# The turned one-hots of a graph-attention walk: four comparisons on GpSimd in place of one on VectorE

## The chip, the core and the metric

The kernel runs on one core of one Trainium2 chip. The core has five engines with instruction streams of their own that meet only at semaphores: TensorE (PE), VectorE (DVE), ScalarE (ACT), GpSimd (POOL) and SyncE (SP). The metric is the device time of one execution in microseconds. Before the change the median of three runs is 6332.08 us (6326.62 to 6333.7).

## What is computed

Four layers of a graph network, each with an attention over 50,000 edges between 3125 nodes and a mixture of experts behind it. The change concerns the attentions of the first three layers. The first two layers hold one each, and the third holds two in a row:

```python
h = jnp.einsum('nd,dhf->nhf', x, W)
al_s = jnp.sum(h * a_src, axis=-1)
al_d = jnp.sum(h * a_dst, axis=-1)
logits = jax.nn.leaky_relu(al_s[src] + al_d[dst], NEG_SLOPE)
m = jax.ops.segment_max(logits, dst, num_segments=num_nodes)
e = jnp.exp(logits - m[dst])
z = jax.ops.segment_sum(e, dst, num_segments=num_nodes)
alpha = e / (z[dst] + 1e-16)
msg = h[src] * alpha[..., None]
out = jax.ops.segment_sum(msg, dst, num_segments=num_nodes)
```

The edges are sorted by their target `dst`; their sources `src` are random.

## The kernel before

`gat_edges` is one walk over all edges, and it runs four times: as `l_edges` in layers 0 and 1, as `l2a_edges` and as `l2b_edges` in layer 2. The edges are cut into 416 tiles of 128 edges. All targets of a tile lie in one block of 128 nodes. 16 tiles (`CK`) are a chunk and four tiles (`GR`) a group, so a walk has 26 chunks (`NCK`) of four groups (`NG4`). There is no scheduler: the order on each engine is the order in which the code writes it, and the waits are written by hand.

What each engine does for chunk c:

- **GpSimd** gathers the source rows, one indirect DMA for each tile (line 780), into `stage`, which has three chunk slots (`SL`). From the fourth chunk on, a group's gathers wait until VectorE has made the messages of that group three chunks back (`msg_built`), and for three further steps of the chunk behind that one.
- **SyncE** loads `rel_b` (line 801): the offset of each edge's target in its block, spread over all partitions, 2048 numbers in bf16 a chunk, in two slots. From the third chunk on it waits until the one-hots of two chunks back are made (`hotT_built`), since they free the slot.
- **VectorE** makes `hotT` (`nodes_hot`, line 829), the one-hots turned so that a partition is a target node and a column is an edge: one comparison of `rel_b` with the partition's number, 128x2048, bf16. There is one `hotT`, so it waits until TensorE has used the chunk before (`expanded`).
- **TensorE** multiplies `hotT` with the targets' share of the logit (`expand`, line 1053), 16 small matmuls into `ps_ad`, and says so by `expanded`.
- **VectorE** sums `ps_ad` (line 834), waits for the chunk's gathered rows, adds (`z`, line 837) and applies the leaky ReLU (`logits`); then come the steps of the maximum over a target's edges (`tile_ends`, `tile_tops`, `edge_maxima`, `exponents`), the messages (`weigh`, line 899, one for each group, two buffers) and the additions into `acc` (line 918).
- **ScalarE** makes the one-hots for the sums and the exponentials; **TensorE** sums the messages of a tile by them (`scatter`, line 1087). In the same walk both also compute edge terms for the last layer.

On VectorE one chunk's code makes the messages and additions of chunk c, the logits and maxima of chunk c + 1, and `hotT` of chunk c + 2, the last behind `exponents`. The loop over chunks is unrolled six times (`PER`). On TensorE a chunk's code ends with `expand` of chunk c + 2, which waits for that `hotT`.

Of the kernel before, what the change touches and what calls it, by code (L numbers as in the profile page):

```python
# [11 lines left out]
ALU = mybir.AluOpType  # L12
# [3 lines left out]
P = 128  # L16
# [33 lines left out]
NCK = STEPS // CK  # L50
GR = 4
# [67 lines left out]
def over_partitions(ap, n=P):  # L119

    return ap.partition_broadcast(n)
# [586 lines left out]
def gat_edges(nc, K, name, h_rows, adp, acc, loops, part):  # L708
# [3 lines left out]
    NG4 = CK // GR  # L712
    SUM0 = 16
    SL, PER = 3, 6
    assert (NCK - 2) % PER == 0 and PER % SL == 0 and PER % 2 == 0
    with Phase(nc, name) as ph:
        stage = ph.sb("stage", [P, SL, CK, RW])
        rel_b = ph.sb("rel_b", [P, 2, CK * P], BF16)
        hotT = ph.sb("hotT", [P, CK * P], BF16)
# [38 lines left out]
        rel_in = [ph.sem(f"rel_in{m}") for m in range(2)]  # L758
# [7 lines left out]
        with nc.Block() as block:  # L766
            @block.gpsimd
            def _(pool):
                for c in range(NCK):
                    for g in range(NG4):  # L770
                        if c >= SL:
                            pool.wait_ge(msg_built, NG4 * (c - SL) + g + 1)
                            if g == 1:
                                pool.wait_ge(lg_turned, c - SL + 2)
                            elif g == 2:
                                pool.wait_ge(ends_placed, c - SL + 2)
                            elif g == 3:
                                pool.wait_ge(inits_made, c - SL + 2)
                        for u in range(g * GR, (g + 1) * GR):
                            nc.gpsimd.indirect_dma_start(out=stage[:, c % SL, u, :], out_offset=None, in_=h_rows,  # L780
                                                         in_offset=bass.IndirectOffsetOnAxis(ap=K.src_t[:, c * CK + u:c * CK + u + 1], axis=0)).then_inc(gathered[c % SL], 16)

            @block.sync
            def _(sp):
                def head_view(buf, rows):
                    if len(head_tiles) > 1:
                        return buf[:, 1, 0:len(head_tiles), :], rows.rearrange("(u p) d -> p u d", p=P)
                    return buf[0:head_tiles[0], 1, 0, :], rows

                def store(c):  # L790
                    sp.wait_ge(e_kept, 2 * c + 3)
                    if c < 0:
                        frm, to = head_view(e_s, part.rows[part.head[0]:part.head[1], :])
                    else:
                        frm, to = e_s[:, c % 2], part.rows[part.edges(c), :].rearrange("(u p) d -> p u d", p=P)
                    sp.dma_start(to, frm).then_inc(e_stored[c % 2], 16)

                for c in range(NCK):
                    if c >= 2:
                        sp.wait_ge(hotT_built, c - 1)  # L800
                    sp.dma_start(rel_b[:, c % 2, :], over_partitions(K.rel_rows[c * CK:(c + 1) * CK, :].rearrange("s e -> (s e)"))).then_inc(rel_in[c % 2], 16)
                    if c == 0:
                        sp.dma_start(we[:], part.we.rearrange("(c p) f -> p c f", p=P)).then_inc(we_in, 16)
                        to, frm = head_view(ea, part.attr[part.head[0]:part.head[1], :])
                        sp.dma_start(to, frm).then_inc(ea_in[1], 16)
                    if c < NTERM:
                        if c >= 1:
                            sp.wait_ge(ea_turned, 2 * c - 1)
                        sp.dma_start(ea[:, c % 2], part.attr[part.edges(c), :].rearrange("(u p) d -> p u d", p=P)).then_inc(ea_in[c % 2], 16)
                    if 1 <= c < 2:  # L810
                        store(-1)
                    if 3 <= c < NTERM + 3:
                        store(c - 3)
                for c in range(NCK - 3, NTERM):
                    store(c)
                for m in range(2):
                    sp.wait_ge(e_stored[m], 16 * (NTERM // 2 + 1))

            @block.vector
            def _(dve):  # L820
                SEG2 = 2
                STEP = SEG2 + 2 + 2 + 2

                def nodes_hot(c, j, i):
                    m = i % 2
                    dve.wait_ge(rel_in[m], j * (PER // 2 * 16) + (i // 2 * 16 + 16))
                    if not (isinstance(c, int) and c == 0):
                        dve.wait_ge(expanded, c)
                    nc.vector.tensor_scalar(hotT[:], rel_b[:, m, :], K.row[:], None, ALU.is_equal).then_inc(hotT_built, 1)

                def logits(c, j, i):
                    m = i % 2
# [54 lines left out]
                def exponents(c, i):  # L887
                    m = i % 2
                    dve.wait_ge(max_turned, c + 1)
                    by_edge = maxT.rearrange("p (k h) -> p k h", h=HEADS)  # L890
                    if loops:
                        nc.vector.tensor_tensor(last_max[:, m], by_edge, bcast(K.last_t[:, bass.ds(c * CK, CK)], HEADS), ALU.mult)
                    nc.vector.tensor_tensor(x[:], lg[:, m], by_edge, ALU.subtract).then_inc(x_made, 1)

                def weigh(c, i, g):
                    if g == 0:
                        dve.wait_ge(p_made, c + 1)
                    dve.wait_ge(summed, c * CK + (GR * g + SUM0 - GR))
                    nc.vector.tensor_tensor(msg[:, g % 2, :, 0:HW].rearrange("p u (h c) -> p u h c", c=HC),  # L899
                                            stage[:, i % SL, g * GR:(g + 1) * GR, 0:HW].rearrange("p u (h c) -> p u h c", c=HC),  # L900
                                            bcast(ps_p[:, g * GR:(g + 1) * GR, :], HC), ALU.mult).then_inc(msg_built, 1)

                def rescale(c, blk):
                    dve.wait_ge(f_placed, c + 1)
                    dve.wait_ge(added, c * CK + GR)
                    to = acc[:, bass.ds(blk, 1), 0:HW].rearrange("p a (h c) -> p (a h) c", c=HC)
                    nc.vector.scalar_tensor_tensor(to, bcast(ps_f, HC), 1.0, to, ALU.add, ALU.mult).then_inc(scaled, 1)
# [14 lines left out]
                def chunk(c, j, i, after):  # L922
                    weigh(c, i, 0)
                    blks = block_ids(nc, mybir.EngineType.DVE, K, c)
                    rescale(c, blks[0])
                    if after >= 1:
                        logits(c + 1, j, i + 1)
                    for g, step in enumerate((tile_ends, tile_tops, edge_maxima)):
                        weigh(c, i, g + 1)
                        if after >= 1:  # L930
                            step(c + 1, i + 1, adds(c, g, blks))
                        else:
                            for u in range(GR):
                                adds(c, g, blks)(u)
                    if after >= 1:
                        exponents(c + 1, i + 1)
                    if after >= 2:
                        nodes_hot(c + 2, j, i + 2)
                    for u in range(GR):
                        adds(c, GR - 1, blks)(u)  # L940

# [1 line left out]
                nc.vector.memset(acc[:], 0.0).then_inc(cleared, 1)  # L943
                dve.wait_ge(cleared, 2)
                dve.sem_inc(added, GR)
                nodes_hot(0, 0, 0)
                logits(0, 0, 0)
                for step in (tile_ends, tile_tops, edge_maxima):
                    step(0, 0, lambda u: None)
                nodes_hot(1, 0, 1)  # L950
                exponents(0, 0)
                with dve.Fori(0, (NCK - 2) // PER) as j:
                    for i in range(PER):
# [76 lines left out]
            def _(pe):  # L1030
# [15 lines left out]
                    last.then_inc(e_made, 1)  # L1046

                def expand(c, m, blks):
                    pe.wait_ge(hotT_built, c + 1)
                    if not (isinstance(c, int) and c == 0):  # L1050
                        pe.wait_ge(lg_made, c)
                    for u in range(CK):
                        last = nc.tensor.matmul(ps_ad[:, u].rearrange("p j h -> p (j h)"), hotT[:, u * P:(u + 1) * P],
                                                adp[:, bass.ds(blks[u], 1)].rearrange("p a j h -> p (a j h)"), start=True, stop=True)
                    last.then_inc(expanded, 1)
# [82 lines left out]
def block_ids(nc, engine, K, c):  # L1138

    _, ids = nc.values_load_multi_w_load_instructions(K.blk_row[0:1, bass.ds(c * CK, CK)], engines=(engine,), min_val=0, max_val=NT,  # L1140
                                                            skip_runtime_bounds_check_because="edge_schedule counts the blocks that a step is past: 0 to NT whatever the edges are")
    return ids
# [2116 lines left out]
```

## Time and profile before

| | |
|---|---|
| median of three runs | 6332.08 us |
| the profiled execution's time | 6330.94 us |
| its span | 6329.2 us |
| busy share of the span: PE, PEld, DVE, ACT, POOL | 73%, 51%, 61%, 37%, 47% |
| the four walks together | 2124 us, POOL busy 1614.28 us, DVE 1632.53 us |

The busy shares are averages over stages that have different limits. The walks are a third of the span. In the stretches of the walks GpSimd's busy time leaves out the 0.30 us ahead of each gather, which the profile puts down to "issue": time in which the engine waited for nothing that the profile shows. In the rows, times are in microseconds from the span's start, "L780" is line 780 of the kernel, and what stands in square brackets is the idle time before an instruction and what ended it.

### The profile page before, as it was taken

What the parts mean: (1) busy time and instruction counts of PE and PEld (TensorE: products, weight loads), DVE (VectorE), ACT (ScalarE), POOL (GpSimd) and SP (SyncE); (2) the same over time, 40 slices, a digit from 0 to 9 for tenths busy, and PEclk for the clock granted to TensorE, in tenths of its full rate; (3) what the DMA queues carried; (4) which work ended last, traced back from release to release, by engine and by line L of the source; (5) the groups of instructions that cost most, each with busy time, mean ns of one, the idle gap of its engine ahead of it and who ended that gap; (6) DMA issues with size and microseconds to landing.
All of it is one profiled execution on the core that took longest, in us unless ns stands there. A gap on an engine that the chain in (4) does not pass through costs nothing. (4 is left out here: it accounts for less than half of the span.)

```text
span 6329.2 us, 80381 instructions
## 1 busy us (share of the span) xinstructions
PE 4633.7 (73%) x19379; PEld 3225.8 (51%) x19380; DVE 3880.1 (61%) x8350; ACT 2370.2 (37%) x5733; POOL 3005.7 (47%) x2942
## 2 busy tenths in 40 slices
PE   0688659638885768866887588879985555487999
PEld 0455436425554645544554444447863333366776
DVE  5587733358875358785877688861148887793111
ACT  0354412125552145443554355542202222472333
POOL 1577532447770067755775477740007776350000
PEclk9899859869997889987999699999996676796999
DMA  4455423235660055544555122210019999461000
GB/s 121 149 189 181 122 68 129 89 107 182 190 176 20 4 166 179 190 128 147 187 181 149 30 35 35 34 27 7 7 60 385 383 379 316 140 212 11 15 10 25
DMA packets 563285, 817.76 MB, mean 129 GB/s; under 512 B 108537, under 2 KB 441942, under 8 KB 562790
## 3 DMA queue, kind: packets, MB, share of 16 engines
q0 software_dynamic: 141088, 377.21, 20.8%
q1 hardware_dynamic: 397914, 425.15, 20.5%
q10 hardware_dynamic: 23952, 11.93, 0.7%
q8 instruction: 93, 1.52, 0.1%
q14 instruction: 238, 1.95, 0.1%
HBM read 656.93 MB, written 157.49 MB: 129 GB/s over the span
## 5 line engine op out<-in xcount | busy, mean ns | idle before, releaser
L780 POOL DMA_INDIRECT l_edges_stage<-l_h_rows,src_t x832 | 806.7, 970 | 355.7 <-issue 246.5
L2517 POOL DMA_INDIRECT l_edge_kv<-l_kv_rows,src_t x416 | 472.0, 1135 | 664.7 <-POOLq L2425 533.0
L2939 POOL DMA_INDIRECT l_gate_edges_srow<-l_gate_src_rows,l_gate_edges_idx x512 | 487.3, 952 | 221.3 <-issue 155.7
L1087 PE MATMUL l_edges_ps_sum<-l_edges_msg,l_edges_hot 128*128 128x264 f32 x1664 | 520.4, 445 | 89.7 <-DVE l_attn_acc L918 52.5
L2570 PE MATMUL l_edge_ps_q<-l_q_q,l_edge_hot 128*128 x832 | 347.2, 590 | 284.3 <-ACT l_edge_hot L2558 284.1
L3075 PE MATMUL l_gate_edges_ps<-l_gate_edges_wide,l_gate_edges_hot_lo 128*128 128x500 f32 x1024 | 449.0, 592 | 84.7 <-DVE l_gate_edges_wide L3001 82.6
L780 POOL DMA_INDIRECT l2a_edges_stage<-l2a_h_rows,src_t x416 | 404.0, 971 | 178.1 <-issue 124.7
L780 POOL DMA_INDIRECT l2b_edges_stage<-l2b_h_rows,src_t x416 | 403.6, 970 | 168.7 <-issue 123.1
L2570 PEld LDWEIGHTS l_edge_ps_q<-l_q_q,l_edge_hot 128*128 128x128 f32 x832 | 235.4, 296 | 395.7 <-issue 348.7
L1087 PEld LDWEIGHTS l_edges_ps_sum<-l_edges_msg,l_edges_hot 128*128 128x128 f32 x1664 | 301.3, 207 | 246.9 <-DVE l_attn_acc L918 165.7
L918 DVE TENSOR_TENSOR l_attn_acc<-l_attn_acc,l_edges_ps_sum 128x264 f32 x832 | 350.1, 421 | 80.6 <-DVE l_attn_acc L918 34.9
L2698 DVE SCALAR_TENSOR_TENSOR x<-l_experts_psb,l3f_g,x 128x256 f32<-128x256 f32 x200 | 96.8, 484 | 434.0 <-PE l_experts_psb L2729 434.0
L3075 PEld LDWEIGHTS l_gate_edges_ps<-l_gate_edges_wide,l_gate_edges_hot_lo 128*128 128x128 f32 x1024 | 191.2, 192 | 302.5 <-issue 266.6
L2767 ACT ACTIVATE l_experts_hT<-l_experts_psa,l_experts_sc_pair 128x320 f32<-128x320 f32 x320 | 195.3, 611 | 355.0 <-PE l_experts_psa L2720 334.5
L3001 DVE TENSOR_TENSOR l_gate_edges_wide<-l_gate_edges_hot_hi,l_gate_edges_val 128x500 f32<-128x500 f32 x512 | 305.5, 670 | 2.2
L1087 PE MATMUL l2a_edges_ps_sum<-l2a_edges_msg,l2a_edges_hot 128*128 128x272 f32 x832 | 261.0, 445 | 52.3 <-DVE l2a_sums_acc L918 23.8
L1087 PE MATMUL l2b_edges_ps_sum<-l2b_edges_msg,l2b_edges_hot 128*128 128x272 f32 x832 | 258.4, 442 | 51.6 <-DVE l_attn_acc L918 24.6
L899 DVE TENSOR_TENSOR l_edges_msg<-l_edges_stage,l_edges_ps_p 128x1056 f32<-128x1056 f32 x208 | 259.5, 1248 | 29.0 <-issue 28.1
L1045 PE MATMUL l_edges_ps_e<-l_edges_we,l_edges_eaT 128*128 128x256 f32 x768 | 217.7, 432 | 79.8 <-issue 79.8
L965 ACT ACTIVATE l_edges_hot<-col,nrel_t 128x128 f32<-128x128 f32 x832 | 263.9, 388 | 0.0
L1887 PE MATMUL l_experts_psb<-l_experts_w,l_experts_hT 128*128 128x256 f32 x1200 | 263.6, 379 | 0.0
L1925 ACT ACTIVATE l_experts_hT<-l_experts_psa,l_experts_b 128x320 f32<-128x320 f32 x240 | 124.9, 522 | 370.2 <-PE l_experts_psa L1877 370.2
(799 smaller groups left out, 10583.2 us busy)
## 6 DMA issues: line engine op xcount, KB each, us to landing
l_edge_e<-e_rows SPq DMA_DIRECT2D x416, 128.0 KB, 6.7
l_val_rows<-l_edge_vj SPq DMA_DIRECT2D x104, 512.0 KB, 10.3
l_agg_stage<-l_val_rows SPq DMA_DIRECT2D x52, 1024.0 KB, 5.3
l_edges_rel_b<-rel_rows SPq DMA_DIRECT2D x52, 512.0 KB, 7.1
l_edges_ea<-in_edge_attr SPq DMA_DIRECT2D x48, 512.0 KB, 4.8
e_rows<-l_edges_e_s SPq DMA_DIRECT2D x48, 512.0 KB, 5.9
l_experts_w<-in_L_ffn_w SPq DMA_DIRECT2D x32, 512.0 KB, 4.9
l_gate_edges_lo_b<-l_gate_edges_lo_rows SPq DMA_DIRECT2D x64, 256.0 KB, 3.2
```

What stands on the lines that cost most here:

```text
L780: nc.gpsimd.indirect_dma_start(out=stage[:, c % SL, u, :], out_offset=None, in_=h_rows, in_offset=bass.IndirectOffsetOnAxis(ap=K.src_t[:, ...
L899: nc.vector.tensor_tensor(msg[:, g % 2, :, 0:HW].rearrange("p u (h c) -> p u h c", c=HC), stage[:, i % SL, g * GR:(g + 1) * GR, 0:HW].rear ...
L918: nc.vector.tensor_tensor(to, to, ps_sum[u][:], ALU.add).then_inc(added, 1)
L965: ins = nc.scalar.activation(hot[:, g, u, :], K.col[:], ACT.Abs, bias=K.nrel_t[:, bass.ds(t, 1)])
L1045: last = nc.tensor.matmul(ps_e[0:n, u * D:(u + 1) * D], eaT[:, u, k, 0:n], we[:, k, :], start=(k == 0), stop=(k == DC - 1))
L1087: nc.tensor.matmul(ps_sum[u][:], hot[:, g, u, :], msg[:, g % 2, u, :], start=True, stop=True).then_inc(summed, 1)
L1887: last = nc.tensor.matmul(psb[(v * GT + t) % 2][:], hT[:, v % 2, f, t * P:(t + 1) * P], w2_s[:, a, f, :], start=(f == 0), stop=(f == FC - 1))
L2517: nc.gpsimd.indirect_dma_start(out=kv[:, m, u, :], out_offset=None, in_=kv_rows, in_offset=bass.IndirectOffsetOnAxis(ap=K.src_t[:, n * EB ...
L2570: last = nc.tensor.matmul(ps_q[2 * s + u // 2][:, u % 2, :], hot[:, s, u * P:(u + 1) * P], q[:, bass.ds(ids[n % 4 * EB + u], 1), :].rearra ...
L2939: nc.gpsimd.indirect_dma_start(out=srow[:, n % 4, u, :], out_offset=None, in_=src_rows, in_offset=bass.IndirectOffsetOnAxis(ap=idx[:, n * ...
L3001: nc.vector.tensor_tensor(wide[:, s, u], bcast(hot_hi[:, n % 3, u, :], GV), val[s][:, u, :].unsqueeze(1).to_broadcast([P, NT, GV]), ALU.mu ...
L3075: nc.tensor.matmul(flat, hot_lo[:, n % 2, u, :], wide[:, n % 2, u].rearrange("p t f -> p (t f)"), start=False, stop=False).then_inc(summed, 1)
```

## The change

`nodes_hot` leaves VectorE's code and goes to GpSimd's. The comparison of a chunk is cut into four of 128x512, one ahead of each group of gathers: the ones of chunk c - 1 stand among the gathers of chunk c, and those of the last chunk behind all gathers. `hotT_built` is counted by the comparison, so SyncE and TensorE wait for four times the count.

```diff
@@ gpsimd
+                def nodes_hot(c, g):
+                    if g == 0:
+                        pool.wait_ge(rel_in[c % 2], 16 * (c // 2 + 1))
+                        if c:
+                            pool.wait_ge(expanded, c)
+                    part = slice(g * GR * P, (g + 1) * GR * P)
+                    nc.gpsimd.tensor_scalar(hotT[:, part], rel_b[:, c % 2, part], K.row[:], None, ALU.is_equal).then_inc(hotT_built, 1)
+
                 for c in range(NCK):
                     for g in range(NG4):
+                        if c >= 1:
+                            nodes_hot(c - 1, g)
                         if c >= SL:
                             pool.wait_ge(msg_built, NG4 * (c - SL) + g + 1)
...
+                for g in range(NG4):
+                    nodes_hot(NCK - 1, g)
@@ sync
-                        sp.wait_ge(hotT_built, c - 1)
+                        sp.wait_ge(hotT_built, NG4 * (c - 1))
@@ vector
-                def nodes_hot(c, j, i):
-                    m = i % 2
-                    dve.wait_ge(rel_in[m], j * (PER // 2 * 16) + (i // 2 * 16 + 16))
-                    if not (isinstance(c, int) and c == 0):
-                        dve.wait_ge(expanded, c)
-                    nc.vector.tensor_scalar(hotT[:], rel_b[:, m, :], K.row[:], None, ALU.is_equal).then_inc(hotT_built, 1)
-
...
-                    if after >= 2:
-                        nodes_hot(c + 2, j, i + 2)
...
-                nodes_hot(0, 0, 0)
...
-                nodes_hot(1, 0, 1)
@@ tensor
-                    pe.wait_ge(hotT_built, c + 1)
+                    pe.wait_ge(hotT_built, c * NG4 + NG4)
```

GpSimd before, from the fourth chunk of the first walk on (ahead of these stand the first three chunks' 48 gathers; `l0_edges_...` are the semaphores of this walk):

```order
L780 DMA l_edges_stage<-l_h_rows,src_t 128x272 [waits l0_edges_msg_built]
L780 DMA l_edges_stage<-l_h_rows,src_t 128x272 x3
L780 DMA l_edges_stage<-l_h_rows,src_t 128x272 [waits l0_edges_lg_turned,l0_edges_msg_built]
L780 DMA l_edges_stage<-l_h_rows,src_t 128x272 x3
L780 DMA l_edges_stage<-l_h_rows,src_t 128x272 [waits l0_edges_ends_placed,l0_edges_msg_built]
L780 DMA l_edges_stage<-l_h_rows,src_t 128x272 x3
L780 DMA l_edges_stage<-l_h_rows,src_t 128x272 [waits l0_edges_inits_made,l0_edges_msg_built]
L780 DMA l_edges_stage<-l_h_rows,src_t 128x272 x3
```

GpSimd after, the same chunk:

```order
L775 TENSOR_SCALAR l_edges_hotT<-l_edges_rel_b,row 128x512 [waits l0_edges_expanded,l0_edges_rel_in0]
L790 DMA l_edges_stage<-l_h_rows,src_t 128x272 [waits l0_edges_msg_built]
L790 DMA l_edges_stage<-l_h_rows,src_t 128x272 x3
L775 TENSOR_SCALAR l_edges_hotT<-l_edges_rel_b,row 128x512
L790 DMA l_edges_stage<-l_h_rows,src_t 128x272 [waits l0_edges_lg_turned,l0_edges_msg_built]
L790 DMA l_edges_stage<-l_h_rows,src_t 128x272 x3
L775 TENSOR_SCALAR l_edges_hotT<-l_edges_rel_b,row 128x512
L790 DMA l_edges_stage<-l_h_rows,src_t 128x272 [waits l0_edges_ends_placed,l0_edges_msg_built]
L790 DMA l_edges_stage<-l_h_rows,src_t 128x272 x3
L775 TENSOR_SCALAR l_edges_hotT<-l_edges_rel_b,row 128x512
L790 DMA l_edges_stage<-l_h_rows,src_t 128x272 [waits l0_edges_inits_made,l0_edges_msg_built]
L790 DMA l_edges_stage<-l_h_rows,src_t 128x272 x3
```

Each group of four gathers now has a comparison ahead of it; the first of a chunk waits for `expanded` and for the load of `rel_b`, and the gathers' own waits stand where they stood, behind the comparison.

VectorE before, behind the chunk's exponents in the first walk's loop:

```order
L893 TENSOR_TENSOR l_edges_x<-l_edges_lg,l_edges_ps_w 128x128 [waits l0_edges_max_turned]
L826 ISA
L829 TENSOR_SCALAR l_edges_hotT<-l_edges_rel_b,row 128x2048 [waits l0_edges_expanded,l0_edges_rel_in0]
L915 REGISTER_ALU
L918 ISA [waits l0_edges_added,l0_edges_summed]
L918 TENSOR_TENSOR l_attn_acc<-l_attn_acc,l_edges_ps_sum 128x264
```

VectorE after, the same place:

```order
L898 TENSOR_TENSOR l_edges_x<-l_edges_lg,l_edges_ps_w 128x128 [waits l0_edges_max_turned]
L920 REGISTER_ALU
L923 ISA [waits l0_edges_added,l0_edges_summed]
L923 TENSOR_TENSOR l_attn_acc<-l_attn_acc,l_edges_ps_sum 128x264
```

The comparison and its wait are gone, and the additions follow the exponents at once.

## Rows read from the trace of the kernel before

**Rows 1.** Page, costliest groups (its first line names the columns): the gathers.

```profile
## 5 line engine op out<-in xcount | busy, mean ns | idle before, releaser
L780 POOL DMA_INDIRECT l_edges_stage<-l_h_rows,src_t x832 | 806.7, 970 | 355.7 <-issue 246.5
...
L780 POOL DMA_INDIRECT l2a_edges_stage<-l2a_h_rows,src_t x416 | 404.0, 971 | 178.1 <-issue 124.7
L780 POOL DMA_INDIRECT l2b_edges_stage<-l2b_h_rows,src_t x416 | 403.6, 970 | 168.7 <-issue 123.1
```

**Rows 2.** Busy time by stretch: the first and the third walk.

```profile
core 0: us, PE busy (x) PEld busy (x) DVE busy (x) ACT busy (x) POOL busy (x), PEclk, DMA share, GB/s
201.00:732.00 531.00, 420.57 (x2024) 284.01 (x2025) 405.70 (x934) 253.70 (x640) 404.27 (x416) 0.90 0.60 182
...
2248.00:2780.00 532.00, 415.71 (x1987) 278.68 (x1987) 408.41 (x945) 264.30 (x730) 404.01 (x416) 0.90 0.60 182
```

**Rows 3.** Waits, 2240 to 2800: waiter, releaser, us in total, times, longest.

```profile
POOL l2a_edges_stage L780 <- issue: 124.7, 409, 0.3
...
DVE l2a_edges_z L837 <- DMA l2a_edges_stage<-l2a_h_rows,src_t: 30.2, 9, 10.7
...
DVE l2a_edges_msg L899 <- issue: 14.8, 3, 5.2
...
POOL l2a_edges_stage L780 <- DVE l2a_edges_msg L899: 0.6, 2, 0.3
```

**Rows 4.** Timeline, third walk: start, duration, engine, line, instruction.

```profile
2511.57 1.18 POOL L780 DMA_INDIRECT l2a_edges_stage<-l2a_h_rows,src_t  x1 [0.30 <-issue]
...
2511.88 0.75 DVE L829 TENSOR_SCALAR l2a_edges_hotT<-l2a_edges_rel_b,row 128x2048 bf16<-128x2048 bf16 x1
...
2513.05 0.95 POOL L780 DMA_INDIRECT l2a_edges_stage<-l2a_h_rows,src_t  x1 [0.30 <-issue]
...
2514.31 0.95 POOL L780 DMA_INDIRECT l2a_edges_stage<-l2a_h_rows,src_t  x1 [0.30 <-issue]
```

**Rows 5.** Single lines, third walk: ns min/median/max, first and last start.

```profile
L780 POOL DMA_INDIRECT l2a_edges_stage<-l2a_h_rows,src_t x416: 949/953/1473, 2248.6 to 2778.2; - x139
L829 DVE TENSOR_SCALAR l2a_edges_hotT<-l2a_edges_rel_b,row x26: 727/748/768, 2255.6 to 2782.6; 128x2048 bf16<-128x2048 bf16 x26
L837 DVE TENSOR_TENSOR l2a_edges_z<-l2a_edges_stage,l2a_edges_ad x26: 291/292/294, 2270.3 to 2788.2; 128x128 f32<-128x128 f32 x26
```

**Rows 6.** Timeline of GpSimd behind the first walk.

```profile
780.39 4.51 POOL L1447 TENSOR_TENSOR l_fin_far_res<-l_fin_far_res,l_fin_b 128x2048 f32<-128x2048 f32 x1
785.00 5.38 POOL L1449 TENSOR_SCALAR l_fin_far_res<-l_fin_far_res 128x2048 f32<-128x2048 f32 x1
790.47 4.51 POOL L1451 TENSOR_TENSOR x<-x,l_fin_far_res 128x2048 f32<-128x2048 f32 x1
```

**Rows 7.** Single line: GpSimd's copies in the last layer (ns min/median/max).

```profile
L1210 POOL COPY l_soft_ft<-l_attn_L x7: 394/607/607, 5370.0 to 5373.4; 128x512 f32<-128x512 f32 x6, 128x256 f32<-128x256 f32 x1
```

**Rows 8.** Timeline, third walk: from `expand` to the chunk's last message.

```profile
2517.14 0.73 PEld L1053 LDWEIGHTS l2a_edges_ps_ad<-l_attn_adp_l2a,l2a_edges_hotT 128*128 128x128 bf16 x16
...
2518.01 0.56 DVE L834 TENSOR_REDUCE l2a_edges_ad<-l2a_edges_ps_ad 128x128 f32<-128x384 f32 x1 [1.52 <-PE l2a_edges_ps_ad L1053]
...
2518.93 0.29 DVE L837 TENSOR_TENSOR l2a_edges_z<-l2a_edges_stage,l2a_edges_ad 128x128 f32<-128x128 f32 x1 [0.36 <-DMA l2a_edges_stage<-l2a_h_rows,src_t]
...
2527.58 1.25 DVE L899 TENSOR_TENSOR l2a_edges_msg<-l2a_edges_stage,l2a_edges_ps_p 128x1056 f32<-128x1056 f32 x1
```

**Rows 9.** Timeline of GpSimd at the kernel's start: one of 16 gathers.

```profile
50.09 0.99 POOL L249 DMA_INDIRECT sched_lines_i<-src_pad,sched_line  x1 [0.31 <-issue]
```

**Rows 10.** Timeline, fourth walk: `z` of two chunks in a row.

```profile
3354.29 0.29 DVE L837 TENSOR_TENSOR l2b_edges_z<-l2b_edges_stage,l2b_edges_ad 128x128 f32<-128x128 f32 x1
...
3373.21 0.29 DVE L837 TENSOR_TENSOR l2b_edges_z<-l2b_edges_stage,l2b_edges_ad 128x128 f32<-128x128 f32 x1
```

## The prediction

> **What bounds the kernel now.** I read the page's costliest groups first, then the stretches of the four attention walks, then the waits in one walk, and last the timeline of a single chunk. The change touches the four walks and nothing else, so the question is what sets the pace inside a walk.
>
> The groups of gathers show 832 + 416 + 416 gathers of about 0.97 us each, and almost all of GpSimd's idle time ahead of them is put down to "issue", about 0.30 us per gather [rows 1]. The remaining large releaser, POOLq L593, is the wait ahead of a walk's first gather. So one gather costs 0.95 + 0.30 us and the next starts 1.26 us after it (2514.31 less 2513.05) [rows 4]. The same 0.3 us stands ahead of a gather at the kernel's start, where hardly anything else moves [rows 9]; it belongs to the instruction and is not back pressure from busy DMA engines. In the third walk the first gather starts at 2248.6 and the last at 2778.2, so 415 pitches take 529.6 us, 1.276 us each [rows 5]. The whole walk's stretch is 532 us, and the first walk's is 531 [rows 2]. **GpSimd paces the walk**: it works or issues from the walk's start to its last gather.
>
> The waits of that walk agree. GpSimd waits for VectorE's messages only 0.6 us in total, so the three slots of `stage` never hold it back, while VectorE waits 30.2 us for gathered rows [rows 3]. VectorE is close behind, though. It runs 18.9 us from one `z` to the next where neither waits [rows 10], and loses up to 5.2 us in one of six chunks, at a turn of its loop [rows 3]. That is about (6 x 18.9 + 5.2) / 6 = 19.8 us a chunk, against GpSimd's 16 x 1.276 = 20.4 us. GpSimd is the bound by about 0.6 us a chunk. The change loads the engine that is the bound and relieves the one that has a little room.
>
> **The change, part by part.** *Removed from VectorE*: one comparison of 128x2048 per chunk, 0.748 us [rows 5], 26 a walk, 104 in all, 78 us of VectorE work. As VectorE waits for GpSimd in every walk, this shortens nothing by itself. It does free the gathers: the gather that ran beside the comparison took 1.18 us against 0.95 us for its neighbour [rows 4]. 104 x 0.23 = 24 us is what I take. The bound above is the gathers' whole excess over their median, 1614.3 us of busy time [rows 1] less 1664 x 0.953 [rows 5], 28 us; the bound below is nothing.
>
> *Added to GpSimd*: four comparisons of 128x512 per chunk, bf16 in and out, against a column of numbers. 26 x 4 x 4 = 416 of them, of which 25 x 4 x 4 = 400 stand between the first and the last gather of a walk and 16 behind the last one. The trace has no comparison and no bf16 work on GpSimd, so the price is bounded from the nearest rows.
> - The nearest is GpSimd's one TENSOR_SCALAR, the maximum with zero on 128x2048 f32: 5.38 us, and 5.47 us from its start to the next start [rows 6]. A quarter of that is 1.37 us. An instruction also has a fixed part: the COPY takes 607 ns for 512 elements and 394 ns for 256 [rows 7], so 607 - 2 x 213 = 181 ns is fixed. That gives (5.47 - 0.18) / 4 + 0.18 = **1.50 us**, which I take, since it is the same kind of instruction.
> - Below: the COPY at 0.61 us, and less by 0.30 if the sequencer's gap ahead of the next gather runs under the comparison, 0.31 us.
> - Above: two passes of the TENSOR_SCALAR price, if comparing, writing a number and the narrow type each cost extra, 2 x 1.37 = 2.7 us.
>
> VectorE did not visibly hold that row up: the additions on GpSimd on either side of it took 4.51 us both times [rows 6].
>
> The Trainium skill speaks for the cheap end: its page GPSIMD Engine Reference, section Engine selection, calls one-input work on GpSimd roughly line-rate. As an estimate by the 1.2 GHz that the same page gives under Specifications, that is 512 / 1.2 = 0.43 us; the sum would be 6331 + 400 x 0.43 - 31 = 6472 us. The row of 5.38 us speaks against it, since by the same estimate its 2048 elements would take 1.7 us.
>
> *Nothing covers the added work.* The four gathers behind each comparison queue behind it, on an engine with no idle time in the walk but the gathers' own 0.30 us. So 400 x 1.50 = **+600 us**.
>
> *Moved*: the one-hots of chunk c are now made while chunk c + 1 is gathered; before, VectorE made them a chunk ahead of that. `logits` of a chunk therefore runs almost a chunk later against the gathers. Does that close a loop through the three slots? From the start of `expand` to the end of the last message of that VectorE chunk is 2517.14 to 2527.58 + 1.25, 11.7 us [rows 8]. GpSimd asks for that message a whole period later, 20.4 + 4 x 1.5 = 26.4 us, so 14.7 us are to spare. The new wait for `expanded` stands ahead of the first comparison of a chunk, and 16 gathers queue behind it. It asks for an `expand` whose last one-hot was finished four gathers, 5.1 us, earlier, while that `expand` with its following sum needs under 1 us (2517.14 to 2518.01) [rows 8]. SyncE now loads `rel_b` when GpSimd's fourth comparison is done, and has about 20 us until the next need. I cost these waits at nothing; the cover is the longer period itself, and they would cost a few us a chunk only if the comparisons were nearly free.
>
> *At the walk's end* the order turns in the change's favour by a little. Now the last `z` comes 2788.2 - 2778.2 = 10.0 us after the last gather's start [rows 5], because VectorE has fallen behind. After, VectorE is caught up and waits: 0.96 for the gather, 4 x 1.50 for the last one-hots, then from `expand` to `z` about 1.4 us (2517.14 to 2518.93, less a wait of 0.36) [rows 8], 8.4 us. That is 1.6 us a walk, 6 to 7 us in all.
>
> **The sum.** 600 - 24 - 7 = +569 us. The profiled execution took 6330.94 us with a span of 6329.2 us, and the median of the runs is 6332.08 us, 1.1 us more. 6331 + 569 = **6900 us**, 9% slower.
>
> **The rivals.**
> - *The comparison is cheap.* If it goes at the COPY's rate, 0.61 us [rows 7], the walks grow by 400 x 0.61 - 31 = +213 us, 6544 us. For it: one input, one output, half the bytes. Against it: the one instruction of this kind in the trace is 2.2 times as dear per element as the COPY. Chance 12%. The skill's line-rate sentence above is this rival.
> - *The comparison is dear.* At 2.7 us, +1080 - 31, the time is 7380 us. For it: a comparison that writes a narrow type is more work than a maximum, and the column operand has to be fetched each time. Against it: nothing but the nearest row. GpSimd's period would be 31 us, so nothing else could come up to it. Chance 15%, about half of it above 7130 us.
> - *Not slower: the comparisons go into the gathers' gaps.* In each chunk GpSimd has 16 gaps of 0.30 us [rows 4]. If the gap ahead of a gather is the sequencer's work and can run under a comparison, a comparison adds only what it takes beyond 0.30 us, and the walks are as fast as before, less the 31 us, 6300 us. The point that decides is 31 / 400 = 0.08 us above the gap: a comparison of up to 0.38 us. No row with 512 elements on GpSimd is below 0.6 us [rows 7], and the sum at my own price with the gap hidden is still 400 x 1.20 - 31 = +449, 6780 us. Chance 3%, most of it "the same".
> - *VectorE or the slots become the bound* cannot decide here: VectorE's 19.8 us a chunk, less 0.75, lies far under 26.4 us, and under 22.8 us at the cheap end as well.
>
> **How the numbers follow.** The forecast, a comparison that adds 1.1 to 1.9 us (6740 to 7060 us), has 70%, with its centre at 6900 us. The cheap rival has 12%, the dear one 15%, the one that ends not slower 3%. The range goes from 6540 us, which takes in the COPY's price, to 7130 us, an added 2.07 us. It leaves out about 7% above and 6% below. A measurement of this kernel can tell about 0.2%, 13 us, from no change. By over 0.2% slower: 97%; within 0.2%: 2%; faster: 1%.
>
> **What would show it.** In the changed profile the TENSOR_SCALAR on GpSimd at the new line 775 should appear 416 times with a mean near 1.4 to 1.5 us, and the first-to-last gather of a walk should take about 675 us in place of 529.6. GpSimd's waits for `msg_built` and `expanded` should stay near nothing; VectorE's idle time should move to the sum over `ps_ad` (waiting for `expand`, and that for the one-hots) and be some 6 us a chunk. The gathers' mean should fall from 0.970 to about 0.955 us. It would be wrong if the comparison were far from 1.5 us, if a chunk's period grew by more than its four comparisons (a closed loop through `expanded` or the slots), or by clearly less (the gap hidden).

## The result, and the profile after

The changed kernel takes 6963.47 us (median of 8 runs, 6960.06 to 6969.97); the kernel before took 6329.16 us beside it. The ratio is 1.1003, 95% interval 1.0991 to 1.1015: **10% slower**, 634 us. The profiled execution took 6962.58 us with a span of 6960.8.

The costliest groups of the changed kernel's page, against [rows 1]:

```profile
L790 POOL DMA_INDIRECT l_edges_stage<-l_h_rows,src_t x832 | 807.0, 970 | 329.5 <-issue 211.4
...
L790 POOL DMA_INDIRECT l2a_edges_stage<-l2a_h_rows,src_t x416 | 403.8, 971 | 165.2 <-issue 157.4
L790 POOL DMA_INDIRECT l2b_edges_stage<-l2b_h_rows,src_t x416 | 404.0, 971 | 155.5 <-issue 106.5
...
L775 POOL TENSOR_SCALAR l_edges_hotT<-l_edges_rel_b,row 128x512 bf16<-128x512 bf16 x208 | 336.4, 1618 | 6.7
...
L1054 PE MATMUL l_edges_ps_ad<-l_attn_adp_l,l_edges_hotT 128*128 x832 | 107.9, 196 | 260.6 <-POOL l_edges_hotT L775 260.3
```

The gathers cost what they cost before, 970 ns each. Beside them stand the comparisons, 1.62 us each, and `expand` on TensorE now waits for them.

Single lines of the changed kernel's third walk (ns min/median/max, first and last start), against [rows 5]:

```profile
L790 POOL DMA_INDIRECT l2a_edges_stage<-l2a_h_rows,src_t x416: 942/956/1036, 2566.8 to 3248.1; - x139
L775 POOL TENSOR_SCALAR l2a_edges_hotT<-l2a_edges_rel_b,row x104: 1552/1586/1879, 2586.6 to 3253.8; 128x512 bf16<-128x512 bf16 x104
L842 DVE TENSOR_TENSOR l2a_edges_z<-l2a_edges_stage,l2a_edges_ad x26: 291/292/293, 2610.9 to 3266.9; 128x128 f32<-128x128 f32 x26
```

From the first gather to the last the walk takes 3248.1 - 2566.8 = 681.3 us in place of 529.6, and the last `z` comes 18.8 us after the last gather's start in place of 10.0.

The waits of that walk, against [rows 3] (2560 to 3290; waiter, releaser, us, times, longest):

```profile
DVE l2a_edges_ad L839 <- PE l2a_edges_ps_ad L1054: 184.3, 25, 36.9
...
PE l2a_edges_ps_ad L1054 <- POOL l2a_edges_hotT L775: 132.8, 25, 30.3
...
POOL l2a_edges_stage L790 <- PE l2a_edges_ps_w L1069: 3.1, 10, 0.3
```

VectorE waits for TensorE and TensorE for GpSimd. The walk's first two chunks make up 53 and 47 us of these sums; in the others VectorE waits 5.7 us a chunk in the mean and TensorE 3.7. GpSimd waits for nobody inside the walk: the 3.1 us are ten pieces of at most 0.3 us each, no more than the gap that a gather always has.

GpSimd's timeline in the third walk, against [rows 4]:

```profile
2903.70 0.95 POOL L790 DMA_INDIRECT l2a_edges_stage<-l2a_h_rows,src_t  x1 [0.30 <-issue]
2904.68 1.58 POOL L775 TENSOR_SCALAR l2a_edges_hotT<-l2a_edges_rel_b,row 128x512 bf16<-128x512 bf16 x1
2906.43 1.02 POOL L790 DMA_INDIRECT l2a_edges_stage<-l2a_h_rows,src_t  x1 [0.17 <-issue]
2907.76 0.96 POOL L790 DMA_INDIRECT l2a_edges_stage<-l2a_h_rows,src_t  x1 [0.30 <-issue]
...
2911.27 1.58 POOL L775 TENSOR_SCALAR l2a_edges_hotT<-l2a_edges_rel_b,row 128x512 bf16<-128x512 bf16 x1
```

From one comparison to the next are 6.59 us; four gathers alone take 4 x 1.26 = 5.04, so a comparison costs 1.55 us here. It starts 0.03 us after the gather ahead of it ends, 0.13 us of the next gather's gap run under it (0.17 in place of 0.30), and that gather takes 0.07 us longer. Of the 400 comparisons between gathers, 48 take 1.78 to 1.88 us, all of them the second of a chunk, which is most of why the mean is 1.62 and the median 1.59; what lengthens them was not tried.

For all four walks, means of the timelines; an end is the time from the last gather's start to the walk's last addition into `acc`:

| kernel | first to last gather | end | four walks against before | measured |
|---|---|---|---|---|
| before | 529.1 us | 42.1 us | | |
| changed | 681.0 | 49.1 | +636 | +634 |

4 x (151.9 + 7.0) = 636 us, which is all of it. 608 us stand between the gathers and 28 us behind the last ones. In the third walk the gathers take 402.9 us in place of 403.1, the comparisons between them 162.1, and the idle time ahead of GpSimd's instructions is 116.4 in place of 126.5.

### The profile page after: what moved, and what is told of

Read it like the earlier page. It is cut to its first block and busy times, and to the rows that moved or that the text cites. A ratio compares the mean times of both kernels' runs of the same rounds, so it can differ in the third digit from the quotient of the medians.

```text
span 6960.8 us, 80693 instructions
## 1 busy us (share of the span) xinstructions
PE 4918.4 (71%) x19379; PEld 3398.2 (49%) x19380; DVE 3843.2 (55%) x8246; ACT 2384.0 (34%) x5733; POOL 3670.8 (53%) x3358
## 5 line engine op out<-in xcount | busy, mean ns | idle before, releaser
L1088 PE MATMUL l_edges_ps_sum<-l_edges_msg,l_edges_hot 128*128 128x264 f32 x1664 | 581.9, 482 | 60.4 <-DVE l_attn_acc L923 36.8
L1088 PEld LDWEIGHTS l_edges_ps_sum<-l_edges_msg,l_edges_hot 128*128 128x128 f32 x1664 | 328.2, 226 | 249.0 <-DVE l_attn_acc L923 169.3
L775 POOL TENSOR_SCALAR l_edges_hotT<-l_edges_rel_b,row 128x512 bf16<-128x512 bf16 x208 | 336.4, 1618 | 6.7
L1088 PE MATMUL l2b_edges_ps_sum<-l2b_edges_msg,l2b_edges_hot 128*128 128x272 f32 x832 | 296.2, 490 | 30.5 <-DVE l_attn_acc L923 17.5
L1088 PE MATMUL l2a_edges_ps_sum<-l2a_edges_msg,l2a_edges_hot 128*128 128x272 f32 x832 | 295.5, 491 | 28.5 <-DVE l2a_sums_acc L923 15.9
L1054 PE MATMUL l_edges_ps_ad<-l_attn_adp_l,l_edges_hotT 128*128 x832 | 107.9, 196 | 260.6 <-POOL l_edges_hotT L775 260.3
```

Source lines behind the costliest of these rows:

```text
L775: nc.gpsimd.tensor_scalar(hotT[:, part], rel_b[:, c % 2, part], K.row[:], None, ALU.is_equal).then_inc(hotT_built, 1)
L1088: nc.tensor.matmul(ps_sum[u][:], hot[:, g, u, :], msg[:, g % 2, u, :], start=True, stop=True).then_inc(summed, 1)
```

## The experiments

Each was run beside the kernel before on the same chip (median 6330.90 us, and 6330.09 us for the last three).

**The cost alone.** VectorE keeps its one-hots; GpSimd makes comparisons for nobody.

```diff
...
                     for g in range(NG4):
+                        if c >= 1:
+                            if c + g >= 2:
+                                pool.wait_ge(spare_made, NG4 * (c - 1) + g)
+                            nc.gpsimd.tensor_scalar(spare[:], spare_in[:], K.row[:], None, ALU.is_equal).then_inc(spare_made, 1)
```

> The kernel before, with VectorE's one-hots left where they were, and with a comparison of 128x512 (bf16, against the column of partition numbers) added on GpSimd ahead of each group of gathers from the second chunk on, into a tile that nobody reads: 400 in all. Theory A (GpSimd paces the walk, each comparison costs its own length there): a walk's gathers take 100 x 1.54 us longer, 684 us in place of 529.6; VectorE has caught up at the walk's end and takes the last z about 3 us after the last gather in place of 10, so 6330 + 616 - 28 = about 6920 us. Theory B (what costs is that the one-hots come a chunk later against the gathers and that TensorE and VectorE wait for them, not GpSimd's time): the one-hots come as before, so about 6330 us. Theory C (half of it each): about 6650 us.

Measured 6940.39 us, ratio 1.0962 (1.0946 to 1.0979), +609 us. Its third walk, the lines of the gathers and of `z`, what `z` waited for, and the page's group of comparisons:

```profile
L789 POOL DMA_INDIRECT l2a_edges_stage<-l2a_h_rows,src_t x416: 944/957/1338, 2553.3 to 3237.6; - x139
L846 DVE TENSOR_TENSOR l2a_edges_z<-l2a_edges_stage,l2a_edges_ad x26: 291/293/293, 2575.2 to 3243.4; 128x128 f32<-128x128 f32 x26
...
  DMA l2a_edges_stage<-l2a_h_rows,src_t: 168.7, 26
```

```profile
L779 POOL TENSOR_SCALAR l2a_edges_spare<-l2a_edges_spare_in,row 128x512 bf16<-128x512 bf16 x100 | 158.9, 1589 | 3.2
```

The gathers take 684.3 us, as A expected, with one-hots that are as early as before. `z` now waits for gathered rows in all 26 chunks, 168.7 us, and comes 5.8 us after the last gather's start. Theory B falls: GpSimd's time, added alone, costs 609 us. That is not a share of the 634, since here VectorE's comparison still holds gathers up (those with no comparison ahead of them average 0.969 us, in the changed kernel 0.953) and the ends are 15 us shorter in sum. A had the ends 28 us shorter, which is most of the 20 us by which its 6920 us was too low.

**The waits alone.** The changed kernel with its order and counts, but from the second chunk on GpSimd compares only 8 of each 512 columns.

```diff
-                    part = slice(g * GR * P, (g + 1) * GR * P)
+                    part = slice(g * GR * P, (g + 1) * GR * P if c == 0 else g * GR * P + 8)
```

> The changed kernel with all its waits, counts and its order, but from the second chunk on GpSimd compares only the first 8 of each 512 columns; the rest of the one-hots stay the first chunk's, so the logits are not the reference's. Theory A: only the fixed part of an instruction is left, 0.1 to 0.2 us each, 40 to 80 us in all, and the longer end of a walk (last z 18.8 us after the last gather's start in place of 10, 35 us for four walks): 6330 + 60 + 35 = about 6425 us. Theory B (the late one-hots and their waits cost): they are as late as in the changed kernel, about 6960 us.

Measured 6472.66 us, ratio 1.0223 (1.0207 to 1.0238), +142 us. The page's group and the third walk's gathers and `z`:

```profile
L775 POOL TENSOR_SCALAR l2a_edges_hotT<-l2a_edges_rel_b,row 128x8 bf16<-128x8 bf16 (+1 forms) x104 | 38.8, 374 | 3.7 <-PE l2a_edges_ps_ad L1054 0.4
```

```profile
L790 POOL DMA_INDIRECT l2a_edges_stage<-l2a_h_rows,src_t x416: 942/959/1292, 2323.2 to 2884.0; - x139
L842 DVE TENSOR_TENSOR l2a_edges_z<-l2a_edges_stage,l2a_edges_ad x26: 291/292/299, 2367.5 to 2900.7; 128x128 f32<-128x128 f32 x26
```

The 104 instructions take 38.8 us, of which four are whole, 4 x 1.59; the 100 of eight columns take 0.325 us each. That is the fixed part, twice what I had expected: the gathers of a walk take 559.9 us (mean of four), 31 more. The late end is there with hardly any work on GpSimd: the last `z` comes 16.7 us after the last gather's start, the four ends are 21 us longer in sum, and 4 x 30.8 + 21 = 144 us stand against the measured 142. GpSimd waits for `expanded` only 0.4 us in that walk, in one piece, though its period is now 559.9 / 415 x 16 = 21.6 us.

**The removal alone.** The kernel before, VectorE's comparison cut to 8 columns from the second chunk on.

```diff
-                    nc.vector.tensor_scalar(hotT[:], rel_b[:, m, :], ...)
+                    n = CK * P if isinstance(c, int) and c == 0 else 8
+                    nc.vector.tensor_scalar(hotT[:, 0:n], rel_b[:, m, 0:n], ...)
```

> The kernel before with VectorE's comparison cut to its first 8 columns from the second chunk on (the rest of the one-hots stay the first chunk's, so the logits are not the reference's): the removal alone, with nothing added to GpSimd. Theory A (GpSimd paces the walk): 0.65 us less for VectorE in each chunk shortens no walk; a few us come back where the gathers no longer run beside the comparison (at most 24 us) and where VectorE is less far behind at a walk's end (at most 4 x 7 us): 6280 to 6330 us. Rival (VectorE paces the walk): 104 x 0.65 = 68 us or more, below 6262 us.

Measured 6317.78 us, ratio 0.9977 (0.9967 to 0.9986), -13 us. The page's group of the third walk's gathers:

```profile
L780 POOL DMA_INDIRECT l2a_edges_stage<-l2a_h_rows,src_t x416 | 399.9, 961 | 178.0 <-issue 123.1
```

68 us less work for VectorE bring 13 us, and they come through GpSimd: a gather's mean falls from 971 to 961 ns, the walk from 529.1 to 524.6 us (mean of four), and the ends stay at 42.3. The four walks are 18 us shorter, so the rest of that execution gave some 5 us back; where stays open. VectorE does not pace the walk, and its comparison did hold the gathers up.

**The same work, earlier.** The four comparisons one behind the other.

```diff
-                        if c >= 1:
-                            nodes_hot(c - 1, g)
+                        if c >= 1 and g == 0:
+                            for n in range(NG4):
+                                nodes_hot(c - 1, n)
```

> The changed kernel with the four comparisons of a chunk one behind the other ahead of the next chunk's first gather, in place of one ahead of each group. GpSimd has the same work, but the one-hots of a chunk are ready about 15 us earlier. Theory A with a late end (in the changed kernel the last chunk's expand waits not for its one-hots but for TensorE's and VectorE's chunk before it, which started late because its own one-hots came at the very end): the last z comes 9 to 10 us after the last gather's start in place of 18.8, so 38 us less, about 6925 us, and the gathers of a walk still take 680 to 686 us. Theory A without it (only GpSimd's work counts): 6963 us. Theory B (lateness is most of the cost): far below 6900 us.

Measured 6922.31 us, ratio 1.0934 (1.0919 to 1.0949), 41 us less than the changed kernel. Its third walk:

```profile
L791 POOL DMA_INDIRECT l2a_edges_stage<-l2a_h_rows,src_t x416: 942/946/1186, 2544.6 to 3220.2; - x139
L843 DVE TENSOR_TENSOR l2a_edges_z<-l2a_edges_stage,l2a_edges_ad x26: 291/291/293, 2573.7 to 3230.4; 128x128 f32<-128x128 f32 x26
```

The last `z` comes 10.2 us after the last gather's start, and the ends are 42.9 us in place of 49.1 (means of four): 25 us. The other 16 to 20 us are between the gathers, 675.9 in place of 681.0 us a walk (mean of four): the gathers take 5.4 us less, since one of a chunk and not four follows a comparison, and the comparisons 5.4 less, none of them above 1.60 us, but the idle time grows by 5.7, since fewer gaps have a comparison running under them. So the late end belongs to the place of the comparisons, not to their cost.

**The price by length.** One comparison of 128x2048 in front.

```diff
                     if g == 0:
...
-                    part = slice(g * GR * P, (g + 1) * GR * P)
-                    nc.gpsimd.tensor_scalar(hotT[:, part], rel_b[:, c % 2, part], ...).then_inc(hotT_built, 1)
+                        nc.gpsimd.tensor_scalar(hotT[:], rel_b[:, c % 2, :], ...).then_inc(hotT_built, NG4)
```

> The changed kernel with one comparison of 128x2048 on GpSimd ahead of the next chunk's first gather, in place of four. An instruction of 8 columns took 0.325 us in the run with the cut comparison and one of 512 columns 1.565 us in the run with all four in front, 2.46 ns a column, so one of 2048 should take 0.31 + 5.04 = 5.35 us against 4 x 1.565 = 6.26 us: 0.9 us less a chunk, 91 us less than with four in front, about 6830 us. If the fixed part were the 0.18 us of the prediction, 3 x 0.18 x 100 = 54 us less, about 6868 us.

Measured 6848.00 us, ratio 1.0816 (1.0801 to 1.0831), 74 us less than with four in front.

```profile
L774 POOL TENSOR_SCALAR l2a_edges_hotT<-l2a_edges_rel_b,row 128x2048 bf16<-128x2048 bf16 x26 | 142.2, 5470 | 0.9
```

The time lies between the two expectations. Four in a row took 4 x 1.563 = 6.25 us in the run before, so the cut into four costs 0.78 us a chunk. From 512 to 2048 columns a column costs 2.54 ns, which leaves 0.26 us for 512 columns' fixed part; from 8 to 512 columns one costs 2.46 ns, which leaves 0.31.

**The price by form.** As the run with spare comparisons, but each of a chunk's four groups has another instruction.

```diff
...
+                            if g == 0:
+                                nc.gpsimd.tensor_scalar(spare_w[:], spare_in[:], K.row[:], None, ALU.is_equal).then_inc(spare_made, 1)
+                            elif g == 1:
+                                nc.gpsimd.tensor_scalar(spare_m[:], spare_in[:], 0.0, None, ALU.max).then_inc(spare_made, 1)
+                            elif g == 2:
+                                nc.gpsimd.tensor_scalar(spare_i[:], spare_in[:], 0.0, None, ALU.is_equal).then_inc(spare_made, 1)
+                            else:
+                                nc.gpsimd.tensor_copy(spare_c[:], spare_in[:]).then_inc(spare_made, 1)
```

> As the run with spare comparisons (the kernel before, VectorE's one-hots left in place, an instruction on GpSimd ahead of each group, into tiles that nobody reads), but each of a chunk's four groups has another form of 128x512 from bf16: group 0 compares with the column and writes f32 (spare_w), group 1 takes the maximum with an immediate zero and writes bf16 (spare_m), group 2 compares with an immediate zero and writes bf16 (spare_i), group 3 copies to bf16 (spare_c). The changed kernel's form took 1.586 us (median). If the narrow output is dear, spare_w is near 1.4 and the others 1.58; if the comparison is dear against the maximum, spare_m is near 1.4; if the column operand is dear, spare_m and spare_i are near 1.4; if any TENSOR_SCALAR of 512 elements costs the same and my fixed part was too small, all three are within 0.05 of 1.58 and the copy is near 0.6.

The single lines of its third walk (one run):

```profile
L783 POOL TENSOR_SCALAR l2a_edges_spare_w<-l2a_edges_spare_in,row x25: 1580/1585/1592, 2509.1 to 3120.7; 128x512 f32<-128x512 bf16 x25
```

```profile
L785 POOL TENSOR_SCALAR l2a_edges_spare_m<-l2a_edges_spare_in x25: 1505/1510/1522, 2515.7 to 3127.2; 128x512 bf16<-128x512 bf16 x25
```

```profile
L787 POOL TENSOR_SCALAR l2a_edges_spare_i<-l2a_edges_spare_in x25: 1517/1526/1692, 2522.4 to 3133.7; 128x512 bf16<-128x512 bf16 x25
```

```profile
L789 POOL COPY l2a_edges_spare_c<-l2a_edges_spare_in x25: 614/620/1042, 2528.9 to 3140.5; 128x512 bf16<-128x512 bf16 x25
```

Writing f32 in place of bf16 changes nothing (1.585 us here, 1.586 in the changed kernel), comparing in place of the maximum adds 0.016 us, the column in place of an immediate 0.06 us. The kind of instruction makes the price: the forms of TENSOR_SCALAR tried here cost 1.51 to 1.59 us, the copy of the same numbers 0.62. The run took 6818.15 us in all.

**Another engine with room.** ScalarE makes the one-hots in two passes where it sat idle, and VectorE's `nodes_hot` is taken out.

```diff
...
+                def nodes_hot(c, m, loaded):
+                    act.wait_ge(rel_in[m], loaded)
+                    if not (isinstance(c, int) and c == 0):
+                        act.wait_ge(expanded, c)
+                    nc.scalar.activation(hotT[:], rel_b[:, m, :], ACT.Abs, bias=K.row[:, 0:1], scale=-1.0).then_inc(away, 1)
+                    act.wait_ge(away, c + 1)
+                    nc.scalar.activation(hotT[:], hotT[:], ACT.Relu, bias=K.ones[:, 0:1], scale=-1.0).then_inc(hotT_built, 1)
...
                     if j is not None:
+                        nodes_hot(c + 2, m, j * 16 + 32)
                         keep_terms(c, m, 1, None)
```

> The kernel before with the one-hots of a chunk made by ScalarE in two passes of 128x2048 (distance from the partition's number, then one less that, cut at zero), ahead of its second wait for the edge terms, where it sat idle for 5.3 us. GpSimd keeps only its gathers. Theory A (GpSimd paces the walk): no more can come back than in the run with VectorE's comparison cut, 13 us: 6315 to 6335 us; if the two passes take more than that idle time, TensorE's expand comes late and the walks grow by what is over, up to 2 us a chunk, 200 us.

Measured 6414.74 us, ratio 1.0139 (1.0123 to 1.0154), +85 us, so the second branch and less than its 200 us. A chunk of its third walk, timeline:

```profile
2560.30 1.99 ACT L987 ACTIVATE l2a_edges_hotT<-l2a_edges_rel_b,row 128x2048 bf16<-128x2048 bf16 x1
2562.32 2.00 ACT L989 ACTIVATE l2a_edges_hotT<-l2a_edges_hotT,ones 128x2048 bf16<-128x2048 bf16 x1
```

```profile
2562.14 1.99 PE L1046 MATMUL l2a_edges_ps_e<-l2a_edges_we,l2a_edges_eaT 128*128 128x256 f32 x8 [1.80 <-issue]
2564.47 2.10 PE L1054 MATMUL l2a_edges_ps_ad<-l_attn_adp_l2a,l2a_edges_hotT 128*128 x16 [0.34 <-ACT l2a_edges_hotT L989]
```

`expand` misses its one-hots by only 0.34 us, but then takes 2.10 us. In the first two walks the gathers run as fast as with VectorE's comparison cut (525 us); in the other two they take 542 and 549, and the ends of all four are 53 us longer in sum. GpSimd no longer sets the pace alone. In the third walk one `z` follows the other after 21.9 us (mean), more than the 20.2 that 16 gathers take in the first two, so GpSimd runs ahead until the slots are full, and from the 16th chunk on it waits for the messages and the turned logits (L1060):

```profile
POOL l2a_edges_stage L781 <- PE l2a_edges_ps_w L1060: 14.7, 10, 2.4
...
POOL l2a_edges_stage L781 <- DVE l2a_edges_msg L893: 8.3, 4, 4.5
```

None of the versions that make all the one-hots beats the kernel before.

## Why the prediction was right, and where not

- **What bounds the walk: right.** GpSimd paces it. The removal alone brought 13 us, the added work alone 609.
- **Nothing covers the added work: right.** In the changed kernel GpSimd waits for nobody inside the walk. The new waits for `expanded` and the slots cost nothing, as forecast, but the cover that I named for them, the longer period, was not needed: I had them cost a few us a chunk if the comparisons were nearly free, and with eight columns they cost nothing either.
- **The price of a comparison: 1.50 us forecast, 1.59 measured (median).** The slope was right to some 5%; the fixed part was too small. I took it from two COPY rows, 0.18 us; for this kind it is 0.26 to 0.31. With 0.31 the same row of 5.47 us [rows 6] gives (5.47 - 0.31) / 4 + 0.31 = 1.60. From one comparison to the next it is 1.55 us, 400 x 1.55 = 620 us, and the 48 long ones add 13: +633 us in place of +600.
- **The relief of the gathers: 24 us forecast, 18 measured** with VectorE's comparison cut, 4 x 4.5. In the changed kernel it does not show in the gathers' mean, 970 ns, where I had said that it falls to 955: the gather behind each comparison takes 1.02 us. The others average 953 ns, 17 ns less than before, which over 4 x 415 gathers is 28 us. So 633 - 28 = 605 us stand against the measured 608.
- **The walk's end: -7 us forecast, +28 measured. This step is wrong**, in its sign, and it is over half of the 65 us between the forecast +569 and the measured +634. I had "VectorE is caught up and waits", and counted from the last gather over four comparisons to `z`, 8.4 us. The changed kernel's end of the third walk:

```profile
3242.52 1.58 POOL L775 TENSOR_SCALAR l2a_edges_hotT<-l2a_edges_rel_b,row 128x512 bf16<-128x512 bf16 x1
...
3244.25 2.13 PE L1054 MATMUL l2a_edges_ps_ad<-l_attn_adp_l2a,l2a_edges_hotT 128*128 x16 [4.79 <-POOL l2a_edges_hotT L775]
...
3248.11 0.95 POOL L790 DMA_INDIRECT l2a_edges_stage<-l2a_h_rows,src_t  x1 [0.30 <-issue]
3249.09 6.26 POOL L775 TENSOR_SCALAR l2a_edges_hotT<-l2a_edges_rel_b,row 128x512 bf16<-128x512 bf16 x4
...
3265.07 0.60 PE L1054 MATMUL l2a_edges_ps_ad<-l_attn_adp_l2a,l2a_edges_hotT 128*128 x16
...
3266.88 0.29 DVE L842 TENSOR_TENSOR l2a_edges_z<-l2a_edges_stage,l2a_edges_ad 128x128 f32<-128x128 f32 x1
```

The last one-hots are ready at 3249.09 + 6.26 = 3255.35, near where I had them, but `expand` uses them only at 3265.07. TensorE and VectorE have a whole chunk to do after the `expand` before it, and that one, at 3244.25, had waited for one-hots that came at the end of the chunk's gathers: 3265.07 - 3244.25 = 20.8 us. In steady state this chunk's work hides under GpSimd's 26 us; at the end nothing follows that could hide it. The lag that I had counted as free while it lasts is paid once at each walk's end. Two runs show it: with the comparisons cut to eight columns the late end stays, and with all four in front it goes.

The rivals: the cheap comparison is the copy's price, 0.62 us, which no TENSOR_SCALAR of 512 columns came near. The Trainium skill's page GPSIMD Engine Reference, section Engine selection, calls one-input work roughly line-rate, by my estimate from its clock 0.43 us for 512 columns. The copy's columns agree with it, 213 ns for 256 of them [rows 7]; a TENSOR_SCALAR's do not, at about 2.5 ns each, and the measurement decides. The dear comparison fell too: neither the narrow type nor the comparing costs anything to speak of. Of the gaps, 0.13 of 0.30 us run under a comparison, where all of 0.30 and a comparison of at most 0.38 us would have been needed.

## What to carry to other kernels

Before moving work to the engine that is less busy by the page, count that engine's issue time: GpSimd was "busy" 404 of 532 us in a walk and had no room at all. A stage that runs a chunk later is free while something longer hides it, and is paid for once at each end, so add the last chunk's chain by itself, from the last wait and not from the last instruction. Take an instruction's fixed part from its own kind.

## What was not expected

- `expand`'s 16 matmuls take 0.60 us where TensorE comes late to them from other work (3265.07 above) and 2.10 to 2.13 us where it had to wait for their one-hots, even for 0.34 us. With ScalarE's one-hots some take 2.0 to 2.1 us with no idle time ahead of them, so the length of the wait does not set it. The granted clock is not what does it. In the stretches around the two slow ones it was 0.63 of full speed in the changed kernel, between its two levels, 1.2 and 2.4 GHz, and full, 2.4 GHz, with ScalarE's one-hots:

```profile
3244.20:3246.50 2.30, 2.13 (x16) 1.63 (x16) 0.08 (x1) 0.00 (x0) 1.92 (x2) 0.63 0.78 68
```

```profile
2564.40:2566.60 2.20, 2.10 (x16) 1.53 (x16) 0.00 (x0) 2.17 (x7) 0.95 (x1) 1.00 0.79 270
```

  (Columns as in [rows 2]; the clock is the third number from the end.) Why it takes 2.1 us was not tried.
- With TensorE waiting some 4 us in each chunk, its granted clock over the third walk's gathers falls from 0.90 [rows 2] to 0.81 of full speed:

```profile
2566.00:3249.00 683.00, 479.71 (x1946) 319.04 (x1947) 389.60 (x898) 263.44 (x714) 565.84 (x516) 0.81 0.47 142
```

  The time between the gathers does not show it: GpSimd's own pieces make up all of that.
